# A graph network whose self-loops are weighed in place instead of gathered

### What does this kernel compute?

```python
src = jnp.concatenate([_s, _d, _loop]); dst = jnp.concatenate([_d, _s, _loop])   # 50000 + 50000 + 6250
def _gcn_prep(edge_index, n_nodes):
    loop = jnp.arange(n_nodes, dtype=edge_index.dtype)
    row = jnp.concatenate([edge_index[0], loop]); col = jnp.concatenate([edge_index[1], loop])
    deg = segment_sum(ones_like(row), row, n_nodes); dinv = rsqrt(deg)
    return row, col, dinv[row] * dinv[col]
def _gcn_conv(x, W, b, row, col, norm, n_nodes):
    h = x @ W
    return segment_sum(h[col] * norm[:, None], row, n_nodes) + b

xn = layernorm(x)                                       # x: 6250 x 256
h = relu(conv(xn, W1, b1)); h = relu(conv(h, W2, b2)); h = relu(conv(h, W3, b3))    # widths 512
x = x + h @ Wfc + bfc + linear_attention(xn)
x = x + moe_ffn(layernorm(x))                           # 8 experts, 2 chosen for each node
```

### What does the change do?

An edge with `src == dst` is marked (64 is added to its tile number), so it matches no tile in the ranking and gets no slot; its place in the list of writes is one behind the slots, filled by an iota. The degree products get 49 more columns, which count the loops of each node. `own` = 1 + that count then weighs the node's own row in `acc` before its neighbours are added: all tiles at once at the head of layer 0, and tile by tile, after the tile is stored, at the end of layers 0 and 1. The even course has 808 slots in 51 steps, and updates tile t in step t + 3. The bias of the attention goes into its product by one matmul of three rows instead of three of one row, and one-hots of the degrees lie at another place in SBUF.

```diff
-STEPS_EVEN, SLOTS_EVEN = 54, 860
+STEPS_EVEN, SLOTS_EVEN = 51, 808
 LAG = STEPS_EVEN - TILES + 1
+LOOP = 64
+BY_ACT = 22
...
@@ rank_edges, vector
             link(dve.tensor_copy(hi, tmp))
+            link(dve.tensor_tensor(count[0], src, dst, ALU.is_equal))
+            link(dve.scalar_tensor_tensor(out=hi, in0=count[0], scalar=float(LOOP), in1=hi, op0=ALU.mult, op1=ALU.add))
...
-            link(dve.memset(pos[:, FULL:EC], -1.0))
...
             dve.drain().then_inc(s_tab, 1)
+            dve.wait_ge(context.s_preset, 1)
...
+            link(dve.tensor_scalar(k.loop, hi, float(LOOP), None, ALU.is_ge))
+            link(dve.scalar_tensor_tensor(out=hi, in0=k.loop, scalar=-float(LOOP), in1=hi, op0=ALU.mult, op1=ALU.add))
...
@@ rank_edges, gpsimd
+            pool.iota(pos, pattern=[[P * P, EC]], base=P - 1 + SLOTS * P, channel_multiplier=P,
+                      allow_small_or_imprecise_dtypes=True).then_inc(context.s_preset, 1)
...
@@ rank_edges, sync
+            context.spread_bias(sp, s_empty)
...
@@ place, scalar
+            for i in range(PAIRS):
+                placing.loops_by_scalar(act, i)
             placing.root(act)
...
@@ place, tensor
-                    for c in range(3):
-                        mm = pe.matmul(to, k.context.ones, k.context.rb[:, c, :], start=False, stop=c == 2)
+                    mm = pe.matmul(to, k.context.ones3, k.context.rb3, start=False, stop=True)
...
@@ place, vector
                 placing.degree_hots(dve, i)
                 if i > 0:
                     add(i - 1)
+                placing.loops_by_vector(dve, i)
...
@@ class Placing
+    def loops_by_vector(self, dve, i):
+        b, (at, end) = i % 2, self.degree_columns(i)
+        dve.wait_ge(self.s_hot, 2 * (i + 1))
+        n = min(BY_ACT, end - at - 1)
+        hot = self.hi_hot[b][:, n:end - at, :]
+        flag = self.k.loop[:, at + n:end].rearrange("p (c a) -> p c a", a=1).to_broadcast([EP, end - at - n, TILES])
+        dve.tensor_tensor(hot[:, :, TILES:2 * TILES], hot[:, :, 0:TILES], flag, ALU.mult).then_inc(self.s_loop[0], 1)
+
+    def loops_by_scalar(self, act, i):
+        b, (at, end) = i % 2, self.degree_columns(i)
+        act.wait_ge(self.s_hot, 2 * (i + 1))
+        for c in range(min(BY_ACT, end - at - 1)):
+            hot = self.hi_hot[b][:, c, :]
+            ins = act.activation(hot[:, TILES:2 * TILES], hot[:, 0:TILES], ACT.Copy, scale=self.k.loop[:, at + c:at + c + 1])
+        ins.then_inc(self.s_loop[1], 1)
...
     def degree_products(self, pe, i):
         pe.wait_ge(self.s_hot, 2 * (i + 1))
+        for one in self.s_loop:
+            pe.wait_ge(one, i + 1)
         for c in range(end - at):
-            mm = pe.matmul(self.k.bank[4][:, 0:TILES], self.lo_hot[b][:, c, :], self.hi_hot[b][:, c, :],
+            mm = pe.matmul(self.k.bank[4][:, 0:2 * TILES], self.lo_hot[b][:, c, :], self.hi_hot[b][:, c, :],
...
@@ invert
+        dve.tensor_scalar(k.own[:, :], k.bank[4][:, TILES:2 * TILES], 1.0, None, ALU.add).then_inc(self.s_deg, 1)
...
@@ class Update
+    def weigh(self, dve, t, stored=1):
+        one = self.k.acc[:, bass.ds(t, 1), :].rearrange("p a n -> p (a n)")
+        dve.wait_ge(self.s_stored, 16 * (t + stored))
+        dve.tensor_scalar(one, one, self.k.own[:, bass.ds(t, 1)], None, ALU.mult).then_inc(self.k.s_own, 1)
...
@@ Layer.sum_all
-        behind = {2: lambda dve, t, s: u.invert(dve, t), 3: u.normalise, 15: u.score} if layer == 2 else {}
+        behind = ({5: lambda dve, t, s: u.weigh(dve, t)} if layer < 2 else
+                  {2: lambda dve, t, s: u.invert(dve, t), 3: u.normalise, 15: u.score})
...
+        if layer == 0:
+            dve.tensor_tensor(k.acc[:, :, 0:D], k.acc[:, :, 0:D],
+                              k.own[:, :].rearrange("p (t a) -> p t a", a=1).to_broadcast([P, TILES, D]),
+                              ALU.mult).then_inc(k.s_own, 1)
+        dve.wait_ge(k.s_own, 1 + layer * TILES)
         c.over(dve, step)
         dve.wait_ge(self.s_add, c.G0 + c.groups)
         if c.even:
+            if layer < 2:
+                u.weigh(dve, TILES - 2)
...
+            else:
+                u.weigh(dve, TILES - 1)
```

More of the change, by code:

```diff
@@ L55 @@
 SHIFT = 7
-assert FULL < EC and 1 << SHIFT == P and GRP == 1 and LAG % 2 == 0 and DEG * PAIRS >= EC
+LOOP = 64
+BY_ACT = 22
+assert FULL < EC and 1 << SHIFT == P and GRP == 1 and TILES <= LOOP and SLOTS_EVEN % BATCH == 0 and DEG * PAIRS >= EC
 class Core:
@@ L108, in allocate @@
     k.dinv, k.mean, k.rstd = sb("dinv", [P, TILES]), sb("mean", [P, TILES]), sb("rstd", [P, TILES])
+    k.own = sb("own", [P, TILES])
     k.stats = sb("stats", [P, TILES, 6])
@@ L145, in allocate @@
     k.results = nc.dram_tensor("results", (2 * TILES * P, D), F32, kind="Internal").ap()
-    k.slots = nc.dram_tensor("slots", (SLOTS * P, 1), I32, kind="Internal").ap()
+    k.slots = nc.dram_tensor("slots", (SLOTS * P + P * EC, 1), I32, kind="Internal").ap()
     k.resid = nc.dram_tensor("resid", (TILES * P, D), F32, kind="Internal").ap()
@@ L152, in allocate @@
     k.s_tick, k.s_meet, k.s_decoded = sem("tick"), sem("all_engines_met"), sem("slots_decoded")
+    k.s_own = sem("own_rows_weighted")
+    hots = 2 * DEG * (P + 2 * TILES) // 2
+    k.loop = k.work[:, hots:hots + EC]
+    k.fixed = k.work[:, hots + EC:TILES * P + 3 * EC]
 def load(k, a):
@@ L270, in __init__ @@
         self.rb = spare[0:1, 388:772].bitcast(BF16).rearrange("p (a n) -> p a n", a=3)
+        self.rb3, self.ones3 = spare[0:3, 388:388 + P].bitcast(BF16), spare[0:3, 324:388].bitcast(BF16)
         self.rest = k.stage[0:1, 0:D]
@@ L274, in __init__ @@
         (self.s_turned, self.s_kept, self.s_keys, self.s_reduced, self.s_row, self.s_negated,
-         self.s_projected, self.s_split, self.s_summed, self.s_preset, self.s_query, self.s_bias) = (k.sem(f"context_{x}") for x in (
+         self.s_projected, self.s_split, self.s_summed, self.s_preset, self.s_bias) = (k.sem(f"context_{x}") for x in (
              "turned", "kept", "keys", "reduced", "max_row", "negated", "projected", "split", "summed",
-             "preset", "query_weights", "bias"))
+             "preset", "bias"))
     def xT(self, t, c):
@@ L333, in preset @@
     def preset(self, pool):
-        pool.memset(self.ones, 1.0).then_inc(self.s_preset, 1)
+        pool.memset(self.ones3, 1.0).then_inc(self.s_preset, 1)
         pool.memset(self.k.mixing[:, 384:512], 0.0).then_inc(self.s_preset, 1)
@@ L349, in split_bias, with spread_bias @@
             rest = self.rest
+    def spread_bias(self, sp, done):
+        sp.wait_ge(self.s_bias, 6)
+        for i in (1, 2):
+            sp.dma_start(self.rb3[i:i + 1, :], self.rb[:, i, :]).then_inc(done, 16)
     def turn_max(self, pe):
@@ L362, in negate @@
         act.activation(self.queries, self.k.bank[7][:, D:2 * D], ACT.Copy, scale=float(DH) ** -0.5
-                       ).then_inc(self.s_query, 1)
+                       ).then_inc(self.s_negated, 1)
     def project(self, pe, t):
@@ L367, in project @@
             pe.wait_ge(self.s_negated, 1)
-            pe.wait_ge(self.s_preset, 4)
+            pe.wait_ge(self.s_preset, 5)
             pe.wait_ge(self.s_kept, TILES)
@@ L418, in _ @@
         def _(act):
-            act.activation(placing.numbers, k.iota[:, :], ACT.Copy).then_inc(placing.s_numbers, 1)
+            act.activation(placing.numbers, k.iota[:, :], ACT.Copy).then_inc(placing.s_deg, 1)
             act.wait_ge(s_norm, 1)
@@ L550, in _ @@
             sp.wait_ge(s_zero, 1)
-            sp.dma_start(k.slots.rearrange("(p c) a -> p (c a)", p=P), k.slot_row[:, :].bitcast(I32)).then_inc(s_empty, 16)
-            sp.wait_ge(s_empty, 16)
+            sp.dma_start(k.slots[0:SLOTS * P, :].rearrange("(p c) a -> p (c a)", p=P), k.slot_row[:, :].bitcast(I32)).then_inc(s_empty, 16)
+            context.spread_bias(sp, s_empty)
+            sp.wait_ge(s_empty, 48)
         @block.gpsimd
         def _(pool):
+            pool.iota(pos, pattern=[[P * P, EC]], base=P - 1 + SLOTS * P, channel_multiplier=P,
+                      allow_small_or_imprecise_dtypes=True).then_inc(context.s_preset, 1)
             context.preset(pool)
@@ L709, in __init__ @@
         self.numbers = k.bank[5][:, 0:P]
-        self.s_numbers, self.s_scaled = k.sem("place_numbers"), k.sem("place_scaled")
+        self.s_scaled = k.sem("place_scaled")
         self.spot_packed = k.wts[0:EP, 5 * EC:7 * EC].bitcast(I32).rearrange("p (a c) -> p a c", a=2)
@@ L713, in __init__ @@
         self.for_act = k.wts[0:EP, 2 * EC:5 * EC].rearrange("p (a c) -> p a c", a=3)
-        hots = k.keys[0:EP, :].bitcast(F16)
+        hots = k.work[0:EP, 0:DEG * (P + 2 * TILES)].bitcast(F16)
         self.lo_hot = [hots[:, b * DEG * P:(b + 1) * DEG * P].rearrange("p (c n) -> p c n", c=DEG) for b in range(2)]
         hots = hots[:, 2 * DEG * P:]
-        self.hi_hot = [hots[:, b * DEG * TILES:(b + 1) * DEG * TILES].rearrange("p (c n) -> p c n", c=DEG)
```

(25 more changed lines are left out.)

### What did one profiled run look like?

One profiled execution on the slowest core, in us unless ns is written; L12 is line 12 of the kernel. 1 busy time (PEld: TensorE's weight loads), 2 busy tenths in 40 slices (PEclk: granted clock), 3 DMA queues, 4 the chain that ended last, 5 costly groups with the idle time before them and its releaser, 6 DMA issues. The chain is left out here.

```text
span 4735.7 us, 76529 instructions
## 1 busy us (share of the span) xinstructions
PE 3948.6 (83%) x12898; PEld 1963.1 (41%) x12899; DVE 2810.5 (59%) x5210; ACT 2122.6 (45%) x5525; POOL 3080.7 (65%) x3241
## 2 busy tenths in 40 slices
PE   3679799787777777789999999889998999859993
PEld 1445344344444444233333333324443344346662
DVE  7999888334444444456666666456666666654444
ACT  1630799444444444344444444344455545422231
POOL 0037777677777777677777777677777777634441
PEclk9666899689999999999999999999999999979997
DMA  2012100333333333577777777677777787621115
GB/s 79 0 32 75 59 0 0 118 114 118 118 119 118 118 118 118 148 214 223 223 221 223 222 223 223 178 211 220 222 221 221 221 256 222 199 89 61 59 60 184
DMA packets 284240, 693.03 MB, mean 146 GB/s; under 512 B 63836, under 2 KB 118042, under 8 KB 284156
## 3 DMA queue, kind: packets, MB, share of 16 engines
q0 software_dynamic: 202080, 590.64, 42.6%
q1 hardware_dynamic: 71280, 90.33, 5.6%
q10 hardware_dynamic: 10796, 11.14, 0.7%
HBM read 627.01 MB, written 65.78 MB: 146 GB/s over the span
## 5 line engine op out<-in xcount | busy, mean ns | idle before, releaser
L1181 POOL DMA_INDIRECT sb_work<-feats,sb_index x2580 | 2448.7, 949 | 849.1 <-issue 715.5
L1259 PE MATMUL bank<-sb_work 128*128 128x512 f32 (+1 forms) x5160 | 2249.2, 558 | 316.5 <-DMA sb_work<-feats,sb_index 260.4
L1205 DVE TENSOR_TENSOR sb_acc<-sb_acc,bank 128x512 f32 (+1 forms) x2580 | 1542.0, 598 | 1314.0 <-PE bank L1259 933.7
L1259 PEld LDWEIGHTS bank<-sb_work 128*128 128x128 f32 x5160 | 909.3, 198 | 1471.2 <-DVE sb_acc L1205 816.4
L1306 ACT ACTIVATE sb_work<-sb_iota,sb_slot_row 128x128 f32<-128x128 f32 x2580 | 819.4, 388 | 306.4 <-PE bank L1259 299.9
L1290 ACT ACTIVATE sb_index<-sb_slot_dst 128x8 int32 (+1 forms) x324 | 64.7, 201 | 1135.1 <-PE bank L1259 1124.8
L814 POOL DMA_INDIRECT slots<-sb_work x410 | 395.6, 965 | 130.0 <-issue 121.9
L1309 ACT ACTIVATE sb_work<-sb_work,sb_ones 128x512 f32<-128x512 f32 x645 | 465.5, 722 | 20.9
L1066 PE MATMUL bank<-sb_wts,sb_stage 128*128 128x512 f32 (+1 forms) x1176 | 460.3, 535 | 2.9 <-ACT sb_stage L1035 2.9
L783 PE MATMUL bank<-sb_work 128*128 128x440 f16 x1700 | 330.2, 350 | 34.4 <-DVE sb_work L770 21.3
L1066 PEld LDWEIGHTS bank<-sb_wts,sb_stage 128*128 128x128 f32 x1176 | 230.1, 196 | 211.2 <-issue 194.5
(11 more groups left out here) (262 smaller groups left out, 2903.4 us busy)
## 6 DMA issues: line engine op xcount, KB each, us to landing
sb_work<-feats,sb_index POOLq DMA_INDIRECT x2580, 3.6
feats<-sb_acc SPq DMA_DIRECT2D x98, 256.0 KB, 3.7
sb_work<-results SPq DMA_DIRECT2D x6, 1792.0 KB, 16.8
slots<-sb_work POOLq DMA_INDIRECT x410
feats<-sb_acc SPq DMA_DIRECT2D x1, 6272.0 KB, 22.8
sb_stage<-resid SPq DMA_DIRECT2D x49, 128.0 KB
y_rows<-sb_wts SPq DMA_DIRECT2D x49, 128.0 KB, 3.3
sb_acc<-in_x SPq DMA_DIRECT2D x1, 6144.0 KB
```

The lines of the kernel that those rows point to most:

```text
L1181: pool.indirect_dma_start(out=self.ring[:, s, 0:self.width], out_offset=None, in_=k.feats[self.layer][:, :], in_offset=bass.IndirectOffset ...
L1205: dve.tensor_tensor(k.acc[:, bass.ds(t, 1), 0:self.width], k.acc[:, bass.ds(t, 1), 0:self.width], k.bank[j % self.BANKS][:, 0:self.width]. ...
L1259: pe.matmul(k.bank[j % self.BANKS][:, 0:self.width], self.hot[:, j, :], self.ring[:, j, 0:self.width], start=True, stop=True).then_inc(sel ...
```

### How long did it take before?

| | before |
|---|---|
| median of 3 runs | 4740.11 us (4737.11 to 4750.47) |
| profiled execution, its own time | 4737.43 us |
| its span in the profile | 4735.7 us |
| TensorE busy | 3948.6 us, 83% |
| GpSimd busy | 3080.7 us, 65% |
| VectorE busy | 2810.5 us, 59% |
| ScalarE busy | 2122.6 us, 45% |

### What happened to the run time?

Run time went down by 3.2%.

| | before | after |
|---|---|---|
| median | 4741.32 us (4 runs, 4737.11 to 4750.47) | 4591.27 us (4 runs, 4582.95 to 4598.97) |
| ratio | | 0.9684, 95% interval 0.9672 to 0.9696 |
| profiled execution, its own time | 4737.43 us | 4598.97 us |
| its span | 4735.7 us | 4597.2 us |
| TensorE / GpSimd busy | 3948.6 / 3080.7 us | 3772.1 / 2964.1 us |

The kernel is 3.2% faster. The profiled execution after is the slowest of its four, so the two spans differ by 138.5 us where the medians differ by 150.

The account below looks back on a forecast made before the run. GpSimd's issuing of gathers was taken to set the pace in the three aggregations. The terms -195 + 25 + 4 + 4 + 9 = -153 us took 4740 to 4587 us, range 4562 to 4622.

Parts of the forecast that it names:

- the main term: In the three aggregations, 156 fewer slots at 1.25 us of GpSimd time each: 195 us less.
- four terms that were to come back: Costs set against the saving: 25 us before the layers, 4 ranking, 4 head of layer 0, 9 after the layers.
- ranking: In the ranking, four more operations over 835 columns: 4 us more.
- place: Before the layers, 25 turns each gain a VectorE product and 22 short ScalarE copies: 25 us more, perhaps 50.
- The head of layer 0: Weighing 49 x 256 elements takes about 15 us while sixteen gathers, 20 us, run, so 4 us show.
- The tails: The last step has 8 slots, not 12, so less update hides behind gathers: 3 us a layer, 9 in all.
- The rival: In the layers, a slot's cost is its one-hot, product or addition; leaving out gathers gives 4735 to 4745 us; no chance given.
- The other side: The 808-slot course does not fit the graph; the other branch, 880 slots a layer, takes some 5,500 us; slower 0.03.

### Why was the prediction right?

Forecast were 4587 us and -153 us; measured were 4591.27 us and -150 us. The direction and the cause held, and the main term came out near its size: 195 us forecast, 193.9 in the run that took away the gathers alone, 182 in the two profiled executions. Of the four terms that were to come back, ranking and place held. The head of layer 0 had a wrong mechanism and came out 8 us too small. The tails had a wrong reason, and their sum, 9 us forecast and 8.8 found, came out right by luck.

**The main cause is the number of gathers that GpSimd issues.** The prediction read 1.25 us a slot from 0.947 us of issuing and 0.30 us between two, and took 156 slots off: -195 us. With 156 gathers left out of the kernel before, and nothing else changed, it took 4546.5 us instead of 4740.4: -193.9 us, although the other engines did all 860 slots a layer. From the other side, the changed kernel with 860 slots again took 4776.5 us (empty slots reading 128 different rows): +185.2 us. The rival, that a slot costs its product or its addition, expected nearly nothing and is out. The gathers left out also moved no bytes, but bytes are out too: layer 0 gathers rows half as wide as layer 1's in as long a time (1099.0 and 1101.6 us before). Within a layer the rate rose slightly, from (1101.6 - 24.3) / 860 = 1.253 to (1041.5 - 24.7) / 808 = 1.258 us in layer 1, so a layer gave 60 us and not 65. The gathers themselves took longer there, 954 ns in the mean for 948, while the gaps between them stayed at 0.30 us. It isn't that as many updates lie among fewer gathers: with 52 gathers a layer left out of the kernel before, layer 1's took 946 ns, and with 860 slots and the weighing they took 953. Whether the weighing beside them does it isn't shown.

**Ranking, four more operations on VectorE, +4 forecast:** the scatters of the next stage began 3.7 us later.

**Place, the one-hot columns that count loops, +25 forecast:** 19.1 us. The premise held that VectorE is full there and sets the end. Its 25 new products took 18.4 us, 0.74 us each, with no wait; the estimate of 1 us each had added a wait that did not come. The 546 short ScalarE copies, 126.0 us of work, ran beside it, and the trace shows no wait of VectorE for them.

**Head of layer 0, +4 forecast:** 12.82 - 0.95 = 11.9 us, and this is the step that failed. The prediction let sixteen gathers, 20 us, run while VectorE weighed all own rows in 15 us, and let 4 us show without saying how. Three were issued before it and one just as it began; the next took 12.82 us, until the multiplication was over. With the factors read from PSUM the multiplication took 13.22 us and no gather was held; the only wait came before the seventeenth gather, 3.76 us, for a product to free the ring of 16 slots, near the size that the prediction had given, and the kernel took 4577.1 us. So the cause was two SBUF operands on VectorE beside a gather of GpSimd, not the ring.

The Trainium skill, "SBUF — State Buffer", section "Who interferes with whom", says that a VectorE instruction with two SBUF inputs contends with a GpSimd instruction that reads SBUF; both traces agree with that rule, 12.82 us against 0.95. The same section infers that `tensor_tensor` does not hold back descriptor generation; for these indirect gathers, which have their indices in SBUF, the 12.82 us contradict it.

**Tails, +9 forecast, 3 a layer, because the last step has 8 slots where it had 12 and hides less of a tile's update:** the reason was wrong. The tail is GpSimd's wait between a layer's last gather and the next layer's first. Layer 0's grew by 7.4 us (24.06 to 31.50), layer 1's by 0.4, and the stretch behind layer 2's last gather by 1.0. From the end of layer 0's last gather to the end of the last but one tile's update it took no longer than before, 9.9 us for 10.3. The growth lies behind: VectorE waited 2.31 us for a store before it weighed that tile, with the last tile's work queued behind it. After that pause, in which TensorE was idle for 3.90 us, its mean granted clock over the last update was 0.58, between its levels of 1.2 and 2.4 GHz, where it had been 1.00, and the last update took 16.2 us instead of 10.7.

With that weighing moved behind the last tile's bias and still 8 slots in the last step, the tails were 25.3 and 21.0 us, against 24.1 and 24.3 before the change, and the kernel took 4575.0 us. So with the short last step kept, all but 1.3 us of layer 0's growth was gone, and layer 1's tail was shorter than before the change. Layer 1 had the wait for the store too, 2.32 us, but its way from the last gather to the end of the last but one tile's update had become 2.4 us shorter (9.0 us for 11.4), and the clock was low there before and after (0.65 and 0.67).

One thing stays open. With 860 slots, whose last step has 12, and the empty slots' indices spread over different rows, layer 0's tail was 28.1 us although the pause and the low clock (0.57) were there: the stretch up to the last but one tile's update took 6.7 us and not 9.9. The kernel before, with 12 slots in the last step as well, took 10.3 us for it, so the 12 slots alone don't explain it.

**The other side** was that the shorter course might not fit the graph. It did: the trace shows 3 x 808 gathers. The price of 5,500 us that was put on it was never measured.

Sum of the terms as found, in the profiled pair: 3.7 + 19.1 + 11.9 + 7.4 + 0.4 + 1.0 = 43.5 us back. The layers gave 42.0 + 60.2 + 60.1 us, and with the 11.9 + 7.4 + 0.4 us that they held that is 182 us for 156 fewer gathers; the difference is the 138.5 us between the two spans. The forecast had 195 us less 42. That the two sums of what came back lie so near owes something to luck: place came out 6 us smaller and the head 8 us larger. So does the nearness of the medians, 150 us for 153: the two profiled executions differ by 14.5 us less than the forecast, mostly because a layer gave 61 us and not 65, and the profiled execution of the changed kernel is the slowest of four that spread over 16 us.

### What carries over to other kernels?

Where one engine issues one DMA for every unit of work, count the units first: here 6,250 loops, which could be weighed in place, were 6% of the slots and gave 150 of 4741 us. Then look at what the replacement does beside that engine: here a VectorE operation of 13.3 us on two SBUF operands held a gather of GpSimd for 12.8 us, and with one operand in PSUM it held none. A wait of 2.3 us for a store, placed ahead of the last tile's work, lengthened that layer's tail by 7.4 us in the profiled execution; put work that nobody waits for behind the work that somebody does.

### What did the runs show that was not expected?

- A gather of 128 rows whose indices are all the same is slow: where empty slots followed full ones, the DMA engines' busy share went from 0.42 to 0.86 and 0.95, while the rate fell from 116 GB/s to between 82 and 92. Over 52 slots in each of three layers it cost 4849.1 - 4776.5 = 72.6 us, 0.47 us a slot, and it vanished when the indices were spread over 128 rows. Padding should point at different rows.
- A gather that started 0.03 us after the start of the long VectorE operation took 0.95 us as usual; the one after it was held for 12.82 us, to 0.81 us beyond the operation's end.
- TensorE's granted clock in the last update of layer 0 was 1.00 before, 0.58 after TensorE had been idle for 3.90 us, and 0.86 with the pause taken out. Three other runs with such a pause (3.74 to 3.94 us) had 0.57, 0.57 and 0.76. The 18 matmuls of this update took 6.78, 11.81 and 8.47 us of TensorE's time.
